# Query projections and sums of squares of the first seven chunks in banks of their own, with a new order of steps, in a delta-rule layer

**Trace summary.** The page is one execution under the profiler, slowest core; times in us unless marked ns, Lnnn a source line. Parts: engine busy times, 40 slices in busy tenths (PEclk is TensorE's granted clock), DMA queues, the critical chain, the costliest instruction groups (busy, mean ns, idle before and its releaser), DMA issues.

```text
span 705.5 us, 24452 instructions
## 1 busy us (share of the span) xinstructions
PE 596.7 (85%) x10028; PEld 481.8 (68%) x10028; DVE 476.2 (67%) x1198; ACT 285.8 (41%) x719; POOL 301.7 (43%) x377
## 2 busy tenths in 40 slices
PE   2888858987887888859999997999985997999964
PEld 2666646655666667758888886887875876888853
DVE  6899766555455453467778668785872886888764
ACT  2678851113345344324544534444523333443421
POOL 4311007765100063149444338635434873556632
PEclk9899979999768678868999997998997999999997
DMA  8549325991111333222312333132232233222201
GB/s 263 166 124 279 120 60 142 210 218 22 33 35 46 52 100 62 32 48 57 96 38 66 66 55 78 48 77 41 49 68 28 46 83 66 53 46 56 51 17 30
DMA packets 122463, 56.91 MB, mean 81 GB/s; under 512 B 91760, under 2 KB 114160, under 8 KB 122352
## 3 DMA queue, kind: packets, MB, share of 16 engines
q1 hardware_dynamic: 122352, 55.35, 34.0%
HBM read 36.36 MB, written 18.95 MB: 78 GB/s over the span
## 4 chain that ended last, share of the span: by engine, by line
PE 30%; SPq 17%; POOL 15%; DVE 15%; DMA 11%; issue 9%; ACT 2%; POOLq 0%; DVEq 0%; ACTq 0%
PE bank L1584 5%; DMA arena<-v_scratch 5%; PE bank L1795 5%; DVE cva L1073 4%; PE bank L1654 4%; POOL seq L582 4%; SPq L371 4%; POOL seq L580 3%; PE bank L1500 3%; SPq L396 3%; SPq L400 3%; POOL arena L591 2%; DMA gram_scratch<-arena 2%; SPq L391 2%; PE bank L1688 2%
## 5 line engine op out<-in xcount | busy, mean ns | idle before, releaser
L1191 DVE SCALAR_TENSOR_TENSOR arena<-bank,small,arena 128x256 f32<-128x256 f32 x192 | 91.6, 482 | 53.9 <-ACT arena L826 49.3
L591 POOL TENSOR_TENSOR arena<-arena,neg_half 128x2 f32<-128x2 f32 (+1 forms) x64 | 61.3, 958 | 122.5 <-DVE arena L1293 77.8
L826 ACT ACTIVATE arena<-bank,small 128x256 f32<-128x256 f32 x64 | 30.3, 473 | 101.8 <-PE bank L1654 101.3
L1654 PE MATMUL bank<-arena,w_k 128*128 128x268 f32 x128 | 56.5, 599 | 8.2 <-DVE seq L1200 8.2
L1165 DVE TENSOR_TENSOR seq<-bank,seq 128x384 f32<-128x384 f32 x64 | 35.2, 557 | 30.7 <-PE bank L1584 20.7
L1584 PE MATMUL bank<-arena 128*64 128x192 f32 x512 | 50.1, 338 | 6.5 <-DVE seq L1165 2.8
L538 POOL TENSOR_TENSOR arena<-seq,powers 128x16 f32<-128x16 f32 x16 | 46.8, 2926 | 12.5 <-issue 8.8
L1654 PEld LDWEIGHTS bank<-arena,w_k 128*128 128x128 f32 x128 | 34.6, 291 | 18.9 <-issue 10.7
L1584 PEld LDWEIGHTS bank<-arena 128*64 128x64 f32 x512 | 35.0, 139 | 15.9 <-issue 7.5
L1073 DVE SCALAR_TENSOR_TENSOR cva<-bank,small,cva 128x256 f32<-128x256 f32 x96 | 40.0, 477 | 8.5 <-ACT cva L707 8.2
L510 POOL TENSOR_TENSOR seq<-seq 128x256 f32<-128x256 f32 x32 | 23.3, 727 | 50.9 <-DVE seq L1165 50.8
(11 more groups left out here) (168 smaller groups left out, 1464.1 us busy)
## 6 DMA issues: line engine op xcount, KB each, us to landing
arena<-fl SPq DMA_DIRECT2D x32, 192.0 KB, 6.7
arena<-fms SPq DMA_DIRECT2D x32, 192.0 KB, 7.1
arena<-xnT_scratch SPq DMA_DIRECT2D x32, 134.0 KB, 3.4
gram_scratch<-arena SPq DMA_DIRECT2D x16, 256.0 KB
arena<-x SPq DMA_DIRECT2D x64, 64.0 KB, 2.3
arena<-v_scratch SPq DMA_DIRECT2D x32, 128.0 KB, 3.7
out<-arena SPq DMA_DIRECT2D x64, 64.0 KB, 2.1
xnT_scratch<-seq SPq DMA_DIRECT2D x2, 1027.0 KB, 6.3
```

The lines of the kernel that those rows point to most:

```text
L591: pool.tensor_tensor(dst, src, half8 if k == U else neg_half[:, 0:k], ALU.pow).then_inc(s[dst_sem], 1)
L826: act.activation(cv[:, t], bank[t % 2][:, 0:B * (C + PAD)].rearrange("p (b t) -> p b t", b=B)[:, :, PAD:], ACT.Copy, scale=conv_w[:, 1 - t ...
L1191: nc.vector.scalar_tensor_tensor(cv[:, t], ps[:, :, j:j + C], conv_w[:, 1 - t // 2, t % 2, j:j + 1], cv[:, t], ALU.mult, ALU.add).then_inc ...
L1654: last = mm(bank[g][:, 0:B * (C + PAD)], w["kq"[kind]][:, kh, P * g:P * g + P], xwin4[:, m % 2, kh], start=(kh == 0), stop=(kh == 1))
```

**Old kernel.**

- time, median of 3 runs: 710.94 us (703.28 to 710.97)
- the profiled execution's own time: 707.35 us
- its span: 705.5 us
- mean granted TensorE clock: 0.899
- busy: TensorE, its weight loads: 596.7 us (85%), 481.8 us (68%)
- busy: VectorE, ScalarE, GpSimd: 476.2 (67%), 285.8 (41%), 301.7 (43%)
- chain that ended last, by engine: PE 30%, SPq 17%, POOL 15%, DVE 15%, DMA 11%, issue 9%

**Reference program.**

```python
h = layernorm(x)
q, k, v = (silu(causal_conv4(h @ W.T, c)) for W, c in ((Wq, cq), (Wk, ck), (Wv, cv)))
beta = sigmoid(h @ Wb.T)
q, k = (t * rsqrt(sum(t * t, -1) + 1e-6) for t in (q, k))      # per head
# delta rule by chunks, state S (64 x 64 per head and batch)
T = inverse(I + tril((k * beta) @ k.T, -1));  u = T @ (v * beta);  w = T @ (k * beta)
ut = u - w @ S;  o = q @ S + tril(q @ k.T) @ ut;  S = S + k.T @ ut
# three causal FIR filters (3, 15, 63 taps) on v, mixed by softmax gates
o = p0 * fir3(v) + p1 * fir15(v) + p2 * fir63(v) + p3 * o + p4 * v
x = x + layernorm(rmsnorm(o) @ Wo.T)
f = layernorm(x);  xr, xk = mix(f, shift(f), mu_r), mix(f, shift(f), mu_k)
x = x + layernorm(sigmoid(xr @ Wr) * (relu(xk @ Wk) ** 2 @ Wv))
```

**Change tried.** In the first seven chunks (`FREE = 7`) the queries are projected into banks 3 and 5 in place of 0 and 1, and the sums of squares go to bank 6 in place of 1. In all chunks each sum of squares is done as two products of 64 rows by 32 columns in place of one of 64 by 64. The second half of the FIR tiles has banks 6 and 7 in place of 3, 6 and 7, and their turned sums bank 4 in place of 4 and 5. On every engine, and in the list of transfers, the steps stand in a new order, in all stages.

```diff
+FREE = 7
...
-            return q % 4 if q < TILES // 2 else (3, 6, 7)[(q - TILES // 2) % 3]
+            return q % 4 if q < TILES // 2 else 6 + q % 2
+
+        def proj_bank(m, t):
+
+            return bank[(3, 5)[t % 2] if t >= 2 and m < FREE else t % 2]
+
+        def sum_bank(m):
+            return bank[6 if m < FREE else 1]
...
-                if q >= TILES // 2 + 3:
-                    pe.wait_ge(s["fir_prod"], q - 2)
-                elif q > TILES // 2:
+                if q >= TILES // 2 + 2:
+                    pe.wait_ge(s["fir_prod"], q - 1)
+                elif q >= TILES // 2:
...
-                if q % 4 == 0 and q >= 8:
-                    pe.wait_ge(s["fir_out"], q // 4 - 1)
-                nc.tensor.transpose(bank[4 + q // 4 % 2][:, P * (q % 4):P * (q % 4) + P], fsum[:, q % (2 * FPAIRS), :],
+                if q % 4 == 0 and q >= 4:
+                    pe.wait_ge(s["fir_out"], q // 4)
+                nc.tensor.transpose(bank[4][:, P * (q % 4):P * (q % 4) + P], fsum[:, q % (2 * FPAIRS), :],
...
                     if m >= 1:
-                        pe.wait_ge(s["conv_" + KQ[2 + g]], 3 * m)
+                        pe.wait_ge(s["conv_" + KQ[g if m <= FREE else 2 + g]], 3 * m)
+                    if m > FREE:
                         pe.wait_ge(s["ssel"], m)
...
+                elif m < FREE:
+                    pe.wait_ge(s["window_odd_in" if m % 2 else "window_even_in"], 32 * (m // 2 + 1))
...
+                        pe.wait_ge(s["conv_" + KQ[2 + g]], 3 * m)
                 else:
                     pe.wait_ge(s["conv_" + KQ[g]], 3 * m + 3)
...
-                pe.wait_ge(s["conv_q1"], 3 * m + 3)
+                if m < FREE:
+                    pe.wait_ge(s["fir_prod"], TILES)
+                    pe.wait_ge(s["ssel"], m)
+                else:
+                    pe.wait_ge(s["conv_q1"], 3 * m + 3)
                 for u in range(U):
-                    for q in HH:
-                        last = mm(bank[1][q, NONE * (U * kind + u):NONE * (U * kind + u) + NONE], sq[q, U * kind + u], ones[q],
-                                  start=True, stop=True)
+                    for t in (slice(0, HALF), slice(HALF, C)):
+                        for q in HH:
+                            last = mm(sum_bank(m)[q.start + t.start:q.start + t.stop, NONE * (U * kind + u):NONE * (U * kind + u) + NONE],
+                                      sq[q, U * kind + u, t], ones[q], start=True, stop=True)
...
             def lead_step(n):
...
+                if 0 <= n + 25 < 8:
+                    gram(n + 25, 0)
...
+                if 0 <= n + 23 < 8:
+                    sumsq(n + 23, 1)
+                    sumsq(n + 23, 0)
+                if 0 <= n + 26 < 8:
+                    proj(n + 26, 1, 0)
+                    proj(n + 26, 1, 1)
...
+                if 0 <= n + 25 < 8:
+                    gram(n + 25, 1)
+                if 0 <= n + 27 < 8:
+                    proj(n + 27, 0, 1)
...
+                if 0 <= n + 27 < 8:
+                    proj(n + 27, 0, 0)
```

In the list of transfers, the chunk steps:

```diff
             def chunk_step(n):
 
-                if 1 <= n + 3 < 9:
-                    values_in(n + 3)
+                if 2 <= n + 4 < 10:
+                    solved_in(n + 4)
+                if 8 <= n + 9 < N:
+                    gram_store(n + 9)
+                if 0 <= n + 1 < 8 and group_first(n + 1) is not None:
+                    blocks_in(group_first(n + 1))
+                if 10 <= n + 11 < N:
+                    window_in(n + 11)
                 if 0 <= n + 1 < 8 and solving(n + 1) is not None:
                     solved_store(solving(n + 1))
-                if 0 <= n + 1 < 8 and group_first(n + 1) is not None:
-                    blocks_in(group_first(n + 1))
                 if 0 <= n < 7:
                     rows_out(n)
-                if 2 <= n + 5 < 10:
-                    solved_in(n + 5)
+                if 1 <= n + 4 < 9:
+                    values_in(n + 4)
                 if 1 <= n + 3 < 9:
                     rows_in(n + 3)
-                if 10 <= n + 12 < N:
-                    window_in(n + 12)
-                if 8 <= n + 10 < N:
-                    gram_store(n + 10)
```

More of the change, by code:

```diff
@@ L426, in lead_step @@
             def lead_step(n):
-                if n + 2 < 0 and group_first(n + 2) is not None:
-                    blocks_in(group_first(n + 2))
+                if 0 <= n + 3 < 1:
+                    rows_in(n + 3)
+                if 0 <= n + 13 < 1:
+                    values_in(n + 13)
+                if 2 <= n + 14 < 10:
+                    window_in(n + 14)
+                if FIRST <= n + 3 < FIRST + 4:
+                    toep_late(n + 3)
+                if 0 <= n + 11 < 8:
+                    gram_store(n + 11)
@@ L430, in lead_step @@
+                if n + 1 < 0 and solving(n + 1) is not None:
+                    solved_store(solving(n + 1))
                 if 0 <= n + 5 < 2:
                     solved_in(n + 5)
[L432 to L443, removed]
-            def chunk_step(n):
-                if 1 <= n + 3 < 9:
-                    values_in(n + 3)
+                if n + 3 < 0 and group_first(n + 3) is not None:
+                    blocks_in(group_first(n + 3))
+            def chunk_step(n):
+                if 2 <= n + 4 < 10:
[6 more added lines that the diff above has]
+                    window_in(n + 11)
@@ L461, in chunk_step @@
-                if 8 <= n + 10 < N:
-                    gram_store(n + 10)
             def tail_step(n):
-                if 9 <= n + 3 < N:
-                    rows_in(n + 3)
+                if 10 <= n + 4 < N:
+                    solved_in(n + 4)
+                if 9 <= n + 2 < N:
+                    rows_in(n + 2)
+                if 7 <= n < N:
+                    rows_out(n)
+                if n + 1 >= 8 and solving(n + 1) is not None:
+                    solved_store(solving(n + 1))
@@ L468, in tail_step @@
                 if 9 <= n + 4 < N:
                     values_in(n + 4)
[L470 to L477, removed]
+            for n in range(-133, 21):
                 lead_step(n)
@@ L655, in chunk_step @@
                 if 0 <= n - 1 < 8:
-                    solve_part(n - 1, 0)
-            def tail_step(n):
+                    power(n - 1, "st2", 3, "r2", rs[:, 1], ve[:, 1], 2)
+                    solve_part(n - 1, 1)
+                if 0 <= n < 8:
+                    power(n, "oms", 2, "ro", ro, oms, U)
+                if 1 <= n + 1 < 9:
+                    norms(n + 1)
+                    direct(n + 1)
+                if 0 <= n - 2 < 7:
+                    power(n - 2, "st3", 3, "r3", rs[:, 2], ve[:, 2], 2)
+                    output(n - 2)
+            def tail_step(n):
+                if 7 <= n - 3 < N:
+                    halo(n - 3)
+                if 9 <= n - 1 < N:
+                    norms(n - 1)
+                if 8 <= n - 2 < N:
+                    power(n - 2, "oms", 2, "ro", ro, oms, U)
                 if 9 <= n - 1 < N:
                     direct(n - 1)
+                if 7 <= n - 4 < N:
+                    power(n - 4, "st3", 3, "r3", rs[:, 2], ve[:, 2], 2)
+                    output(n - 4)
+                if n - 2 >= 8:
+                    solve_part(n - 2, 0)
                 if 8 <= n - 2 < N:
-                    power(n - 2, "st2", 3, "r2", rs[:, 1], ve[:, 1], 2)
+                    power(n - 2, "st1", 3, "r1", rs[:, 0], ve[:, 0], 2)
                 if n - 2 >= 8:
@@ L667, in tail_step @@
                     solve_part(n - 3, 2)
[L668 to L683, removed]
+                if 8 <= n - 2 < N:
+                    power(n - 2, "st2", 3, "r2", rs[:, 1], ve[:, 1], 2)
+            for n in range(-133, 21):
                 lead_step(n)
@@ L751, in sequence @@
                 if 0 <= b < B:
+                    a_tap(b, 2)
+                    a_silu(b, 1)
+                    a_tap(b, 3)
                     a_vb(b, 0)
+                    a_gT_out(b)
                     a_win_out(b, 0)
-                    a_xT_out(b, 3)
+                    a_silu(b, 2)
+                    a_win_out(b, 1)
+                    a_vb(b, 1)
+                    a_silu(b, 3)
+                    a_tap(b, 4)
+                    a_tap(b, 5)
                 if 0 <= b + 1 < B:
@@ L953, in lead_step @@
-                if 0 <= n + 20 < 8:
-                    tap(n + 20, 0)
+                if 0 <= n + 24 < 8:
+                    silu(n + 24, 1)
+                if 0 <= n + 23 < 8:
+                    gram_out(n + 23, 0)
+                if 0 <= n + 24 < 8:
+                    tap(n + 24, 2)
+                if 0 <= n + 6 < 1:
+                    low_out(n + 6)
+                if 0 <= n + 24 < 8:
+                    tap(n + 24, 3)
+                    silu(n + 24, 0)
+                    silu(n + 24, 2)
@@ new lines, in lead_step @@
+                if 0 <= n + 4 < 1:
+                    off_out(n + 4)
+                if 0 <= n + 23 < 8:
```

(104 more changed lines are left out.)

422 lines of the change are left out of this document (154 added, 268 removed).

**Forecast.** It took TensorE's waits for shared banks 0 and 1 to bound the first chunks, and a full TensorE the scan. 13 + 7 us off 711 gave about 691 us, range 672 to 709.

**After the run.** The edit saved 3.5% of the run time.

The changed kernel takes 683.59 us in the median (680.59 to 685.99, four runs) beside 710.96 us for the kernel before (703.28 to 715.44, four runs). The ratio is 0.9653 with a 95% interval of 0.96 to 0.9706.

The account below looks back on a forecast made before the run.

Parts of the forecast that it names:

- 13 us saved ahead of the scan: First chunks' preparation: each chunk falls from 13.3 us to TensorE's own work, some 10; about 13 us saved by the fourth.
- 7 us by the split sums: Scan: twice the records take about 1.5 us instead of 2.35 per chunk; eight chunks give 6 to 7 us.
- the ring of shared banks: First chunks' preparation: keys, queries and sums share banks 0 and 1 in turn, so TensorE waits; new banks cut this.
- In the scan TensorE is busy all 55 of 55 us, so what it saves comes off.: Scan: TensorE is full there, so the split sums' saving over eight chunks gives 6 to 7 us.
- The order of stores and loads I count as nothing.: List of transfers: the changed order of stores and loads was counted as nothing, with wide bounds.
- Fewer FIR banks cost 0 to 3 us.: Second FIR half: two banks instead of three and one output bank instead of two cost 0 to 3 us.
- The rival, eight scan steps each 4 us longer by waits for values or solved blocks,: Scan: the new order's waits add 32 us, so the kernel takes about 723 us; slower was given 0.14.

**Why the prediction was right, and where its sum was not.**

The forecast was 691 us, made of 13 us saved ahead of the scan and 7 us by the split sums; 683.59 us were measured, ratio 0.9653 (0.96 to 0.9706). The direction and the main place were right. The two terms were not: one was too small, the other had the wrong sign, and a third, counted as nothing, was not nothing.

**The main cause: the ring of shared banks ahead of the scan was cut, by banks and order together.** A chunk there fell from 13.3 to 7.4 us, and the stretch from the first Gram product to the fourth Gram store from 49.99 to 29.71 us; the end came 24.1 us earlier in the profiled runs. With the new banks but the old order the kernel took 709.27 us, no gain (0.9994); with the new order put in ahead of the scan alone it took 692.06 us (0.9689). With all of the change but the queries back in the keys' banks it took 715.08 us (1.0041). The prediction named the banks and let the order follow; neither brought a gain without the other.

**Mis-sized: "the chunk falls to TensorE's own work, some 10 us, so 13 us".** The sum took TensorE's busy time of the stretch, 10.9 us a chunk, as a floor. It was measured at a granted clock of 0.76 to 0.79, and that clock went with the waits: it was 0.73 and 0.74 in the two kernels named above whose chunks still took 11 to 14 us, and 0.94 in the changed kernel. About the same instructions (445 for 448) were then busy 27.8 us instead of 42.7. The term was 20 us in that stretch, not 13. The Trainium skill says on "TensorE: Matmul & The Clock Gate", section "What's actually happening", that the clock is throttled by default and that activity releases it; the rise from 0.76 to 0.94 agrees.

**Wrong sign: "split sums save 0.8 us a chunk, 6 to 7 us in the scan".** The sums themselves came as forecast: 128 records take 1.40 us ahead of the scan where 64 had taken 2.03. On the Trainium skill's page "TensorEngine Tiling (Array Packing)", section "Tiling Modes", different tiles may load weights and multiply in parallel; this pair of numbers agrees. But with whole sums the changed kernel takes 669.65 us (0.9406 against 0.9653), so the split cost 14 to 18 us, nearly all in the scan: split ahead of the scan alone, it takes 672.95 us (0.9453). The new scan order puts the first half of the sums between the keys-by-state product, the 16x16 products and the solve's product. In this run of small products TensorE stood 1.05 to 1.56 us in six of the first eight steps, with no wait to explain it; by the traces it stood for its own instructions (last section). In five of these steps the clock fell to half at that pause, and the next key projection took up to 3.9 us instead of 2.1. Moving one large product of 1.99 us into the run, with sums still split, brought the granted clock over three steps from 0.92 to 1.00, the steps from 28.7 to 25.1 us and the kernel to 670.59 us (0.9418). With whole sums the same move gained nothing (670.27 us, 0.944). So the loss came from the split sums standing in that run, and not from their number alone, which is the same with the move. Of 10.7 us in three steps 4.1 were the pauses and 6.6 the lower clock; no run parts the two. Nor is the number free: the split alone in the kernel before changed nothing in all (713.43 us, 1.0015), and its trace has five pauses of 2.2 to 2.6 us against two of about 1 us.

**"In the scan TensorE is busy all 55 of 55 us, so what it saves comes off."** In the kernel with the moved product TensorE was busy all of 77.5 us over three scan steps with whole sums, and all of 75.3 with split ones: there the inference held, 0.74 us a step. It failed where the split brought pauses and a lower clock, which the busy share of the kernel before couldn't show. In the changed kernel TensorE was busy 81.9 of 86.0 us.

**"The order of stores and loads I count as nothing."** Of the new order the prediction priced only the projections that run ahead. With whole sums the new order of the scan's steps, on all engines and in the transfers, is worth some 16 us (0.9629 with the old one, 0.9406 with the new). With split sums most of this was hidden: 0.9689 and 0.9653 overlap. In the traces with whole sums it lies in scan steps 0 to 5 (133.8 us with the old order, 129.0 with the new) and 10 to 15 (100.4 and 94.1). One Gram store moved alone behind the first solve's store changed nothing (681.94 us, 0.9641, beside 680.92 us, 0.9647, without it); no run moved all of the stores and loads alone, so their part in it stays open.

**"Fewer FIR banks cost 0 to 3 us."** No cost shows: the last pair of FIR tiles stood at 164.36 us before and 162.59 us after. But kernels with the same FIR steps had it as late as 169.3 us, so a cost of that size couldn't be seen.

**The rival, eight scan steps each 4 us longer by waits for values or solved blocks,** did not come as such: the first eight steps took 226.4 us where they had taken 237.8. In the middle of them steps of 27.9 to 29.6 us stood where 25.9 to 27.5 had stood, 5.1 us in three steps, by pauses and clock.

That the total came within 8 us of the forecast is in part luck: a gain ahead of the scan half as large again as the forecast one, and an uncounted one in the scan's order, paid for the loss through the sums.

**What to carry to other kernels.**

A busy time is worth what the granted clock beside it says: where TensorE is throttled and waits, cutting the wait can save twice, so work out the new busy time at full clock as the other bound. When small products are gathered into one run, look there for pauses that no wait explains, read the granted clock of the steps behind it, and put a large product that is ready anyhow into the run. And banks of their own bring nothing until the list of steps uses them.

**What the runs showed of the hardware that was not expected.**

By the traces TensorE stood for its own instructions. Between 173 and 525 us the fourteen traces of this case hold 73 pauses of 0.3 us or more on TensorE that the profile gives to no engine and no transfer. 72 of them ended 2.1 to 2.9 us after a transfer of 16 KB on the instruction queue q8 had started; of all product records there about one in eight starts that long after one. The number of these transfers goes with TensorE's products: 80 with whole sums, 84 with half of them split, 88 with all split (1,024 records more). The pauses come where many short products stand together: 15.1 us in the changed kernel, 2.2 with whole sums, none with whole sums and the moved product. This is read from the traces; no run changed the supply of instructions alone.

TensorE's granted clock fell to half (from 2.4 to 1.2 GHz) without such a pause, too, while the engine was busy all the time. In the kernel before it did so after small products alone (32x32x32, whole sums and the first Gram products); TensorE's windows there:

```profile
365.51:368.79 3.28, 3.28 (x111) 1.00 0.36 63
368.79:372.20 3.41, 3.41 (x28) 0.50 0.26 38
```

In the changed kernel a single product of 1.99 us over the whole array, moved between the small ones, kept it at 1.00 over three steps. Making the sums of squares smaller, and so 0.3 us per half shorter, made the whole kernel 14 to 18 us slower.
